# The norms' scale and shift move into the weights and biases that read them

### What does this kernel compute?

```
n   = tanh(out @ Wni.T + bni + r * (x @ Wnh.T + bnh))
x   = norm((1 - z) * n + z * x) * g0 + b0
for k in range(2):                                   # layers 1a, 1b
    q = x @ Wq[k].T + bq[k];  kk = x @ Wk[k].T + bk[k]
    x = norm(x + (attn(q, kk, mask) @ x) @ Wc[k].T) * ln_g[k] + ln_b[k]
y = x + (softmax(mask(x @ Wq @ (x @ Wk).T / 16)) @ (x @ Wv)) @ Wo + bo
x = norm(y) * g2 + b2                                # layer 2
h = heads(softmax(mask(q @ k.T / sqrt(32))) @ v)     # layer 3, 8 heads, biases on q, k, v
x = norm(h @ Wo + bo + x) * g3 + b3
```

### What was edited?

The weights that read a normalized row are multiplied by the norm's scale while they are loaded and split, and the norm's shift, taken through those weights, is added to the biases. The values of layers 1a and 1b, which have no bias, get one more matmul with a row of shifts (high half in partition 0, low half in partition 32); layer 2's folded query product gets a bias. The transposes then need neither scale nor shift: ScalarE casts the PSUM bank to the high half, and VectorE subtracts that from PSUM. GpSimd's pass for the residual stays. The step times of the schedule are changed with it, and the software DMA queue's scratch space is smaller.

```diff
+        "g0", "b0", "g1a", "b1a", "g1b", "b1b", "g2", "b2", "r", "z", "h", "bq2", "s1a", "s1b", "s2", "s3"]
...
+FOLDED = [("q1a", "s1a"), ("k1a", "g0"), ("c1a", "g0"), ("q1b", "s1b"), ("k1b", "g1a"), ("c1b", "g1a"),
+          ("q3", "s3"), ("k3", "g2"), ("v3", "g2")]
...
         for dt in range(DT):
             add("PE", ("xt", layer, b, dt), TURN, ("ACT", ("norm", layer, b)))
         for dt in range(DT):
-            add("ACT", ("xt", layer, b, dt), 1.33, ("PE", ("xt", layer, b, dt)))
-            add("DVE", ("xt", layer, b, dt), 0.6, ("ACT", ("xt", layer, b, dt)))
+            add("ACT", ("xt", layer, b, dt), 0.55, ("PE", ("xt", layer, b, dt)))
+            add("DVE", ("xt", layer, b, dt), 0.63, ("ACT", ("xt", layer, b, dt)))
         add("Pool", ("affine", layer, b), 4.6, ("PE", ("xt", layer, b, 1)))
...
+        pieces, by = [], dict(FOLDED)
+        for name, width in WIDTH:
+            a = COL[name][0]
+            if name in by:
+                pieces += [(a + kt * width, a + (kt + 1) * width, bias(by[name], kt)) for kt in range(DT)]
+            elif pieces and pieces[-1][2] is None and a + DT * width - pieces[-1][0] <= 1024:
+                pieces[-1] = (pieces[-1][0], a + DT * width, None)
+            else:
+                pieces.append((a, a + DT * width, None))
...
+        SHIFTED = [("q1a", 0, "b0", SCALE["1a"]), ("k1a", 0, "b0", 1.0), ("q1b", 0, "b1a", SCALE["1b"]), ("k1b", 0, "b1a", 1.0)]
+        SHIFTED += [(name, c, "b2", SCALE["3"] if name == "q3" else 1.0) for name in ("q3", "k3", "v3") for c in range(DT)]
...
             @block.sync
             def _(sp):
+                sp.dma_start(bc[:, 0:NB_IN], bcols).then_inc(b_in, 16)
+                sp.dma_start(rp[:], rep).then_inc(r_in, 16)
                 sp.dma_start(foldr[:].rearrange("p a b c -> p (a b c)"), wfold).then_inc(f_in, 16)
                 sp.dma_start(raw[:], wraw).then_inc(w_in, 16)
-                sp.dma_start(wg[:], wgen).then_inc(c_in, 16)
-                sp.dma_start(rp[:], rep).then_inc(c_in, 16)
-                sp.dma_start(bc[:, 0:NB_IN], bcols).then_inc(c_in, 16)
-                sp.dma_start(bo_rows[:].rearrange("p a d -> p (a d)"), rep_bo).then_inc(c_in, 16)
-                sp.wait_ge(c_in, 64)
+                sp.dma_start(bo_rows[:].rearrange("p a d -> p (a d)"), rep_bo).then_inc(o_in, 16)
+                sp.dma_start(wg[:], wgen).then_inc(g_in, 16)
+                sp.wait_ge(g_in, 16)
...
+                pool.wait_ge(id1, 1)
+                pool.wait_ge(b_in, 16)
+                for n, beta in enumerate(("b0", "b1a", "b1b")):
+                    for kt in range(DT):
+                        nc.gpsimd.tensor_scalar_mul(spread[:, n, kt, :], f32(ones[:]), bias(beta, kt)).then_inc(spread_done, 1)
...
                 act.wait_ge(f_in, 16)
+                act.wait_ge(kT_scaled, 1)
                 nc.scalar.copy(foldh[:], foldr[:]).then_inc(f_hi, 1)
-                act.wait_ge(q_scaled, len(SCALED))
-                for a, b in chunks:
-                    nc.scalar.copy(wh[:, a:b], raw[:, a:b]).then_inc(w_hi, 1)
+                act.wait_ge(w_in, 16)
+                act.wait_ge(scales, 4)
+                for n, (a, b, g) in enumerate(pieces):
+                    if g is None:
+                        nc.scalar.copy(wh[:, a:b], raw[:, a:b]).then_inc(w_hi, 1)
+                    else:
+                        nc.scalar.activation(wh[:, a:b], raw[:, a:b], ACT.Copy, scale=g).then_inc(w_hi, 1)
                 for g in range(4):
                     act.wait_ge(fold_mm, g + 1)
                     a = RAW + g * D
-                    nc.scalar.activation(wh[:, a:a + D], psG[:, g, 0:D], ACT.Copy, scale=fold_scale(g)).then_inc(fold_hi, 1)
+                    nc.scalar.activation(fold32[:, g, :], psG[:, g, 0:D], ACT.Copy, scale=fold_scale(g)).then_inc(fold_flat, 1)
+                    nc.scalar.activation(wh[:, a:a + D], psG[:, g, 0:D], ACT.Copy, scale=fold_row(g)).then_inc(fold_hi, 1)
...
+                dve.wait_ge(b_in, 16)
+                for to, g, layer in (("s1a", "g0", "1a"), ("s1b", "g1a", "1b"), ("s3", "g2", "3"), ("s2", "g1b", "2")):
+                    c, a = BCOL[to], BCOL[g]
+                    nc.vector.tensor_scalar_mul(bc[:, c:c + DT], bc[:, a:a + DT], SCALE[layer]).then_inc(scales, 1)
+                dve.wait_ge(r_in, 16)
+                dve.wait_ge(f_in, 16)
+                nc.vector.tensor_mul(foldr[:, 1], foldr[:, 1], row("g1b").unsqueeze(1).to_broadcast([P, DT, D])).then_inc(kT_scaled, 1)
...
+                for n, (a, b, g) in enumerate(pieces):
+                    dve.wait_ge(w_hi, n + 1)
+                    if g is None:
+                        nc.vector.tensor_sub(wl[:, a:b], raw[:, a:b], f32(wh[:, a:b])).then_inc(w_lo, 1)
+                    else:
+                        nc.vector.scalar_tensor_tensor(out=wl[:, a:b], in0=raw[:, a:b], scalar=g, in1=f32(wh[:, a:b]),
+                                                       op0=ALU.mult, op1=ALU.subtract).then_inc(w_lo, 1)
+                for g in range(4):
+                    dve.wait_ge(fold_hi, g + 1)
+                    a = RAW + g * D
+                    nc.vector.scalar_tensor_tensor(out=wl[:, a:a + D], in0=psG[:, g, 0:D], scalar=fold_row(g),
+                                                   in1=f32(wh[:, a:a + D]), op0=ALU.mult, op1=ALU.subtract).then_inc(fold_lo, 1)
+
+                dve.wait_ge(shift_mm, 1)
+                for n, (name, c, _, scale) in enumerate(SHIFTED):
+                    nc.vector.tensor_scalar(bias("b" + name, c), psS[:, 0, n:n + 1], bias("b" + name, c), scale,
+                                            ALU.add, ALU.mult).then_inc(shifted, 1)
+                dve.wait_ge(q2_mm, 1)
+                c = BCOL["bq2"]
+                nc.vector.tensor_copy(bc[:, c:c + DT], psT[:, 0, 0:DT]).then_inc(shifted, 1)
...
+                nc.vector.tensor_add(row("b1b"), row("b1b"), psT[:, 1, 0:D]).then_inc(r_done, 1)
+
+                dve.wait_ge(value_hi, 1)
+                dve.wait_ge(vrow_zero, 1)
+                nc.vector.tensor_sub(vrow[32:33].rearrange("p a d -> p (a d)"), psS[32:33, 1, :],
+                                     f32(vshift[32:33]).rearrange("p a d -> p (a d)")).then_inc(value_done, 1)
...
+                for n, (name, c, beta, _) in enumerate(SHIFTED):
+                    for kt in range(DT):
+                        mm = nc.tensor.matmul(psS[:, 0, n:n + 1], raw_tile(name, kt, c * P, (c + 1) * P), bias(beta, kt),
+                                              start=(kt == 0), stop=(kt == DT - 1))
+                mm.then_inc(shift_mm, 1)
+                pe.wait_ge(spread_done, 3 * DT)
+                for n, name in enumerate(("c1a", "c1b")):
+                    for kt in range(DT):
+                        mm = nc.tensor.matmul(psS[:, 1, n * D:(n + 1) * D], spread[:, n, kt, :], raw_tile(name, kt, 0, D),
+                                              start=(kt == 0), stop=(kt == DT - 1))
+                mm.then_inc(value_mm, 1)
+                pe.wait_ge(fold_flat, 4)
+                for c in range(DT):
+                    for kt in range(DT):
+                        mm = nc.tensor.matmul(psT[:, 0, c:c + 1], fold32[:, kt, c * P:(c + 1) * P], bias("b1b", kt),
+                                              start=(kt == 0), stop=(kt == DT - 1))
+                mm.then_inc(q2_mm, 1)
+                for kt in range(DT):
+                    mm = nc.tensor.matmul(psT[:, 1, 0:D], spread[:, 2, kt, :], fold32[:, DT + kt, :],
+                                          start=(kt == 0), stop=(kt == DT - 1))
+                mm.then_inc(rows_mm, 1)
...
-                    elif kind == "xt":
-                        _, layer, b, dt = k
-                        act.wait_ge(g_ready.sem, g_ready.at(k))
-                        g, beta = bias("g" + layer, dt), bias("b" + layer, dt)
-                        nc.scalar.activation(parts(k)[0], gbank(k), ACT.Identity, bias=beta, scale=g).then_inc(hi.sem, 1)
-                        nc.scalar.activation(xf[slot(b)][:, dt, :], gbank(k), ACT.Identity, bias=beta, scale=g)\
-                            .then_inc(whole.sem, 1)
...
-                    elif kind in ("q", "k", "v", "hx"):
+                    elif kind in ("xt", "q", "k", "v", "hx"):
                         act.wait_ge(g_ready.sem, g_ready.at(k))
-                        if k[1] == "3" and k[0] != "v" and k[3]:
+                        if k[0] in ("q", "k") and k[1] == "3" and k[3]:
...
-                    elif kind in ("wd", "xt"):
-                        s = slot(k[1] if kind == "wd" else k[2])
+                    elif kind == "wd":
+                        s = slot(k[1])
                         high, low = parts(k)
                         dve.wait_ge(whole.sem, whole.at(k))
-                        nc.vector.tensor_sub(low, (flt if kind == "wd" else xf)[s][:, k[-1], :], f32(high)).then_inc(lo.sem, 1)
-                    elif kind in ("q", "k", "v", "hx"):
```

(79 more changed lines are left out.)

### What does the profiler show before the change?

How to read it: one execution, slowest core, us unless ns; L and a number is a source line. 1 busy time by engine, 2 the same in 40 slices (tenths; PEclk the granted TensorE clock), 3 DMA queues, 4 the chain that set the end, 5 groups by cost and what they waited for, 6 DMA issues and landing times.

```text
span 2746.5 us, 42067 instructions
## 1 busy us (share of the span) xinstructions
PE 2283.7 (83%) x14104; PEld 1967.7 (72%) x14104; DVE 2199.4 (80%) x5386; ACT 1636.2 (60%) x3454; POOL 514.6 (19%) x248
## 2 busy tenths in 40 slices
PE   3888888887989878888888888888988889888886
PEld 2777776776768767777767777677876778767775
DVE  4687977779877898788886888867888778878786
ACT  3455764567744676447764577544875458745585
POOL 1221112211122121221121211222012220123101
PEclk7999999999999999999999999999999999999998
DMA  5001320013200132001310023200221002210011
GB/s 169 1 1 30 78 56 9 1 34 73 57 8 1 40 75 48 9 1 46 75 43 9 1 48 76 47 1 7 56 70 39 1 15 65 61 32 1 24 47 39
DMA packets 76094, 102.56 MB, mean 37 GB/s; under 512 B 13792, under 2 KB 46560, under 8 KB 75488
## 3 DMA queue, kind: packets, MB, share of 16 engines
q1 hardware_dynamic: 58976, 82.91, 10.6%
q0 software_dynamic: 16896, 16.78, 4.0%
HBM read 57.69 MB, written 8.39 MB: 24 GB/s over the span
## 4 chain that ended last, share of the span: by engine, by line
PE 55%; DVE 32%; ACT 5%; issue 5%; POOL 1%; DMA 1%; SPq 0%; POOLq 0%; DVEq 0%; ACTq 0%
PE group_bank L1189 34%; PE transposed_bank L1195 9%; PE scores_bank L1189 9%; DVE xT_low L1086 5%; DVE probs L1107 3%; DVE probsT_low L1114 3%; DVE ln_stats L943 2%; DVE x_nodes L949 2%; DVE one_over_count L1019 2%; DVE x_nodes L982 2%; PE group_bank L1254 1%; ACT probsT_high L905 1%; DVE ln_newton L975 1%; DVE nan_without_edge L1150 1%; DVE ln_var L968 1%
## 5 line engine op out<-in xcount | busy, mean ns | idle before, releaser
L897 ACT ACTIVATE probs<-probs,negated_row_max 128x512 f32<-128x512 f32 x704 | 509.4, 725 | 191.6 <-DVE negated_row_max L1107 185.8
L1107 DVE CUSTOM_DVE_ANT_0 probs<-scores_bank,mask_bias 128x512 f32<-128x512 f32 x704 | 467.4, 682 | 80.3 <-PE scores_bank L1189 54.8
L1114 DVE TENSOR_TENSOR probsT_low<-transposed_bank,probsT_high 128x512 fp32r<-128x512 f32 x704 | 466.3, 683 | 65.6 <-ACT probsT_high L905 64.3
L1195 PE MATMUL transposed_bank<-identity,probs 128*128 128x128 f32 x2816 | 412.3, 278 | 51.5 <-DVE probsT_low L1114 39.9
L905 ACT CAST probsT_high<-transposed_bank 128x512 fp32r<-128x512 f32 x704 | 394.7, 587 | 90.8 <-PE transposed_bank L1195 84.6
L828 POOL TENSOR_TENSOR x_nodes<-x_nodes,rows_replicated 128x1024 f32<-128x1024 f32 x80 | 197.3, 2466 | 1252.0 <-PE group_bank L1284 1032.8
L1195 PEld LDWEIGHTS transposed_bank<-identity,probs 128*128 128x128 f32 x2816 | 332.0, 143 | 118.5 <-issue 55.4
L1189 PE MATMUL group_bank<-xT_low,weights_high 128*128 128x512 f32 x512 | 216.3, 422 | 136.1 <-DVE xT_low L1086 134.8
L1189 PE MATMUL group_bank<-probsT_low,v 128*128 128x256 f32 x1024 | 282.4, 307 | 55.7 <-DVE take_more L1024 54.9
L1189 PE MATMUL group_bank<-probsT_high,v 128*128 128x256 f32 x1024 | 261.9, 288 | 0.0
L1189 PEld LDWEIGHTS group_bank<-probsT_low,v 128*128 128x128 f32 x1024 | 200.7, 196 | 60.7 <-DVE take_more L1024 58.4
(11 more groups left out here) (155 smaller groups left out, 5363.9 us busy)
## 6 DMA issues: line engine op xcount, KB each, us to landing
x_unsplit<-in_x SPq DMA_DIRECT2D x16, 512.0 KB, 3.7
x_features<-in_xT SPq DMA_DIRECT2D x16, 512.0 KB, 4.4
labels_T<-in_adjT POOLq DMA_DIRECT2D x16, 512.0 KB, 5.9
mask_bias<-in_adj POOLq DMA_DIRECT2D x16, 512.0 KB, 5.8
stack_q<-q_high SPq DMA_DIRECT2D x128, 64.0 KB, 2.0
stack_k<-q_high SPq DMA_DIRECT2D x128, 64.0 KB, 2.0
stack_q<-xT_high SPq DMA_DIRECT2D x128, 64.0 KB, 2.0
stack_k<-xT_high SPq DMA_DIRECT2D x128, 64.0 KB, 2.0
```

The lines of the kernel that those rows point to most:

```text
L897: nc.scalar.activation(ring(k), ring(k), ACT.Exp, bias=nmax[:, shift_col(k)], scale=-1.0, accum_out=rsum[:, slot(u[1]), u[2], it:it + 1]). ...
L1107: nc.vector.tensor_tensor_reduce(out=ring(k), in0=psS[:, n % 2, :], in1=mbias[slot(b)][:, it, :], scale=1.0, scalar=HIGHEST, op0=ALU.add, ...
L1114: nc.vector.tensor_sub(ptl[slot(u[1])][:, :, o], turned(k).rearrange("p (j i) -> p j i", j=NT), f32(pth[slot(u[1])][:, :, o])).then_inc(pt ...
L1195: mm = nc.tensor.transpose(ps[:, n * P:(n + 1) * P], src, ident[:])
```

### What were the times without the change?

| | us |
|---|---|
| median of 3 runs (lowest, highest) | 2753.37 (2749.87, 2756.58) |
| profiled execution, its own time | 2748.26 |
| its span | 2746.5 |
| PE busy | 2283.7 (83%) |
| VectorE (DVE) busy | 2199.4 (80%) |
| ScalarE (ACT) busy | 1636.2 (60%) |
| GpSimd (POOL) busy | 514.6 (19%) |
| chain that ended last | PE 55%, DVE 32%, ACT 5%, issue 5% |

### Did it help?

The edit cost 0.55% of the run time.

| | us |
|---|---|
| median before, beside it (6 runs) | 2751.61 |
| median after (6 runs; lowest, highest) | 2765.59 (2762.68, 2767.35) |
| ratio after to before, 95% interval | 1.0055 (1.0036 to 1.0073) |
| span of the profiled execution | 2760.7 |
| mean granted clock of PE | 0.921 (before 0.937) |

The account below looks back on a forecast made before the run. The prediction took PE's projections to wait on the norm's low-half subtraction, 5% of the chain. Terms -81 - 12 + 15 + 8 = -70 us gave about 2683, then 2677 us with help to the other batch; range 2635 to 2725.

Parts of the forecast that it names:

- the 128 extra matmuls: PE, values' shift: 128 more matmuls of 256 columns at 2.88/24 = 0.12 us each, adding 15 us.
- The low half's subtraction: VectorE after a norm's transposes: reading PSUM instead of two SBUF operands cuts it from 1680 to 683 ns.
- ScalarE's cast: ScalarE after the transposes: the high half becomes a plain cast, 579 ns as for v_high.
- The longer start: Kernel start: small weight pieces, shift products and a later weight load add about 8 us, a guess.
- 81 us from the subtraction: Chain of waits at the norm's hand-over: 137 x (1 - 683/1680) = 81 us go.
- 12 us from ScalarE: ScalarE at the norm's hand-over: 128 whole copies dropped and a plain cast; 12 us saved on the chain.
- The wait aimed at: PE's next projections wait for VectorE's subtraction after a norm; 137 of 2746.5 us of the chain end there.
- The share of the chain of waits: Waits ending in VectorE's subtraction: 5% of the chain, 137 of 2746.5 us, scaled to a saving of 81 us.
- The new order: All engines: the order of instructions is made anew with new prices, which may give or take 30 us.
- The way to the other side: VectorE beside GpSimd: subtraction stays at 1680 ns wherever it reads from, +11 us, 2764 us; chance of slower 0.07.
- GpSimd was what slowed the two-operand SBUF subtraction: VectorE at the norm: the excess of 1680 over 683 ns is a collision with GpSimd's scale and shift.

### Why was the prediction wrong: 128 matmuls of 33 rows among 128-row ones cost 77 us, not 15?

**Main cause.** The new matmul that adds the norm's shift to the values reads 33 rows of the array while those around it read 128. With that alone changed to 128 rows (the other 95 are zeros) the kernel took 2689.5 us instead of 2765.6: 76 us, and with the new matmuls left out it took 2688.2 us, 77 us less. So the change without this cost is worth -59 us (2748.8 us before in the same runs, ratio 0.9779, 0.9762 to 0.9796), and with it +14 us.

**The step that failed.** The prediction put the 128 extra matmuls at 15 us, from a row of 24 matmuls in 2.88 us, 0.12 us each. That price belongs to matmuls of 128 rows in a row of their like. With 33 rows, the three steps around one take 0.21 + 0.31 + 0.22 = 0.74 us in the trace, where they take 0.36 us with 128 rows and the two that remain without it 0.24. The prediction took a price by the columns and never looked at the rows, which stand in the diff (`ones[0:33, :]`). With 64 rows the kernel took as long as with 33 (2765.0 us), with 96 as long as with 128 (2691.8 us). The Trainium skill says in "TensorEngine Tiling (Array Packing)", Key Properties, that switching the tiling mode drains TensorE, and under Available Configurations it lists row tilings of 64 and 32 rows beside the 128 rows without tiling. The traces fit this, with 0.38 us for a change there and back and none at 96 rows; that a matmul of 33 rows runs in such a mode is inferred, as no record names one. Nor did any run put two small matmuls side by side. So that the price belongs to the change, and not to each small matmul, is argued from the 128-row matmul behind the small one: its own successor starts 0.22 us after it and not 0.12.

**The clock.** The steps make 128 x 0.38 = 49 us of the 76, by estimate. With the instructions in the order of the kernel before, taking 128 rows for 33 saved 45 us, at mean granted clocks of 0.927 and 0.934 (medians of four runs each). In the change's own order it saved 76 us, and the clock rose from 0.921 to 0.951. With two levels, 1.2 and 2.4 GHz, that is 2 x 0.079 x 2761 = 436 us at the lower one against 2 x 0.049 x 2688 = 263 us. One stage of the trace shows how: 8 us with four 33-row matmuls, PE busy 6.78 of it, then 6.8 us at 1.2 GHz; with 128 rows no fall in the same stage. That the 33-row matmuls bring the clock down in this order is shown, since nothing else was changed. That the clock is the remaining 27 us is not shown: no run held it. And with 128 rows the old order, at 0.934, took no longer than the new one at 0.951 (2691.8 and 2689.5 us).

**What held, and what did not.** The low half's subtraction was to fall from 1680 to 683 ns, and fell to 684. ScalarE's cast took 588 ns, against 579 in the forecast. The longer start was put at 8 us: the first labels transfer was issued at 36.56 instead of 30.02 us, 6.5 us later. But the gain itself was put too high. The forecast had 81 us from the subtraction and 12 us from ScalarE, less 8 us for the start: 85 us. With the new matmuls left out the kernel was 61 us faster than before, some 24 us short of that. With the 77 us that the extra matmuls cost in place of the 15, the forecast's sum would be -81 - 12 + 77 + 8 = -8 us, where +14 was measured. That the sum as forecast, -70 us, lies near the -59 us of the kernel with 128 rows is in part luck: those matmuls cost 1 us there and not 15.

**The wait aimed at.** PE's wait for the subtraction fell from 134.8 to 18.6 us, but not by the shorter subtraction alone. With the old order and 128 rows PE still waited 99.3 us for it, and the kernel took 2691.8 us, no longer than in the new order. The share of the chain of waits, from which the forecast took its 81 us, fell to 1% there too (5% before). How many of the 57 to 61 us come from the subtraction, and how many from ScalarE's shorter work, no run separates.

**The new order.** The prediction allowed 30 us either way for it. With 33 rows the new order is 29 us slower than the old (2765.6 and 2736.8 us), with 128 rows the two are alike (2689.5 and 2691.8). So the order costs time only together with the 33-row matmuls; the granted clock falls along with it there (0.921, in the old order 0.927).

**The way to the other side** that was named, VectorE staying slow beside GpSimd whatever it reads, with 2764 us, gave nearly the measured time for a reason that is not the measured one: 684 ns on average, 693 at most, rule it out. That GpSimd was what slowed the two-operand SBUF subtraction before (675 to 2910 ns) was not tested by itself. The Trainium skill, "GPSIMD Engine Reference", Specifications, says that GpSimd contends with VectorE instructions that have two SBUF inputs; the fall to 684 ns agrees with it. GpSimd's own additions for the residual fell from 2645 to 2418 ns at the same time.

**Left open.** Part of the freed wait came back elsewhere, and this is not taken apart. With 128 rows in the new order PE's idle time is 382 us against 463 before, 81 us less, while its wait for the subtraction is down by 111 (134.8 to 23.5). PE's waits for the softmax's maxima rose from 41 to 71 us and for the low half of the probabilities from 40 to 68. In the old order with 128 rows these two are 31 and 35 us. Where the 24 us lie by which the gain fell short is open as well.

### What carries over to other kernels?

A matmul's price is read from matmuls of its own shape, rows included: before one of few rows (33 and 64 were measured here) goes between matmuls of 128, look for the steps between starts, and pad it to 128 rows with zeros if nothing else is gained by the small form. Here the padding cost 1 us at most that the runs show: 2689.5 us with the padded matmuls, 2688.2 us with none. When idle time falls as forecast and the time does not, look at what busy time grew by, and at the granted clock, before the schedule is blamed. A wait that shrinks is no measure of the gain: with 128 rows PE's wait for the subtraction was 99 us in one order of instructions and 24 us in the other, and the kernel took 2692 and 2689 us.

### What was not expected of the hardware?

A matmul of 33 or 64 rows between matmuls of 128 cost 0.38 us beyond the 0.12 us of one with 128 rows, at full clock; 96 rows cost nothing. These steps count as busy time in the profile (381 ns a matmul, no idle time before it), so PE's busy time reads 2406 us with 33 rows and 2306 us with 128, for the same work; the lower clock has a part in that. And such stretches can be followed by the lower clock, though PE shows as busy for 6.78 of 8.00 us, while with 128 rows 6.37 of 8.00 us and a longer wait were not.
